# Edge convolutions of a graph network: a compare, a small product and a sum change places in VectorE's turn

## The edit

On VectorE, in the loop over both convolutions, three things move. The compare that makes the eighth tile's one-hot rows, with its wait for TensorE's additions, goes from behind the second product to behind the fourth. In convolution 0 the vectors' part of a supertile's second half goes from the end of its turn to the next turn, behind the first product; there the spreading of the first half now stands ahead of the splitting of the second. The low part of the first half goes ahead of the second half's sum, so that this sum is the last operation of a turn. No operation is added or taken out.

```diff
--- before.py
+++ after.py
@@ -1247,18 +1247,16 @@
                         dve.wait_ge(q_done[l], s * 2 + 2)
                     products_of(s, b, 0, first)
                     if prior:
+                        if l == 0:
+                            vectors(s - 1, 1 - b, 1)
+                        spread_half(s - 1, 1 - b, 0, first)
                         split_half(s - 1, 1 - b, 1, first)
-                        spread_half(s - 1, 1 - b, 0, first)
                     products_of(s, b, 1, first)
                     if prior:
                         low_half(s - 1, 1 - b, 1)
                     if not first:
                         dve.wait_ge(o_done[l], s * 2 - 2)
                     V.tensor_tensor(oh_h[:, b, :, :], bc(one_sup(src_h, s), NH), repeat(iota_f[:, 0:NH], 1, T),
-                                    ALU.is_equal).then_inc(l_done[l], 1)
-                    if not first:
-                        dve.wait_ge(sc_mm[l], s * T)
-                    V.tensor_scalar(oh5[:, b, AT, :], iota_f[:, 0:CW], src_v[:, bass.ds(s, 1), AT], None,
                                     ALU.is_equal).then_inc(l_done[l], 1)
                     reduce_half(s, b, 0, first)
                     dve.wait_ge(gl_in[p][b][1], n * 16 * (T // 2))
@@ -1272,16 +1270,20 @@
                         spread_half(s - 1, 1 - b, 1, first)
                     products_of(s, b, 3, first)
                     split_half(s, b, 0, first)
+                    if not first:
+                        dve.wait_ge(sc_mm[l], s * T)
+                    V.tensor_scalar(oh5[:, b, AT, :], iota_f[:, 0:CW], src_v[:, bass.ds(s, 1), AT], None,
+                                    ALU.is_equal).then_inc(l_done[l], 1)
+                    low_half(s, b, 0)
                     reduce_half(s, b, 1, first)
-                    low_half(s, b, 0)
-                    if l == 0:
-                        vectors(s, b, 1)
 
                 for b in range(2):
                     step(b, b, 1, True)
                 with dve.Fori(1, PAIRS) as i:
                     for b in range(2):
                         step(i * 2 + b, b, i + 1, False)
+                if l == 0:
+                    vectors(NSUP - 1, 1, 1)
                 split_half(NSUP - 1, 1, 1, False)
                 spread_half(NSUP - 1, 1, 0, False)
                 low_half(NSUP - 1, 1, 1)
```

## The computation

```python
src, dst = edge_index[0], edge_index[1]
rhat = edge_vec / (norm(edge_vec) + 1e-12);  sh1 = rhat * sqrt(3.0)
# convolution 0
w = relu(edge_attr @ w1 + b1) @ w2 + b2              # 100000 x 320
x = node_attr[dst]                                   # gathered rows
msg_s = einsum('ei,eij->ej', x, wa) * inv            # 16 values
msg_v = einsum('ei,eij,ec->ejc', x, wb, sh1) * inv   # 4 vectors of 3
out = seg_mean(concatenate([msg_s, msg_v]), src, N)  # 28 values a node
# norms, then convolution 1 with weights of its own
msg = (einsum('ei,eij->ej', s0[dst], wa)
       + einsum('eic,ec,eij->ej', v0[dst], sh1, wb) / sqrt(3.0)) / sqrt(20)
node1 = seg_mean(msg, src, N)
```

## The kernel as it stood

| | before |
|---|---|
| time, median of 3 runs (lowest to highest) | 3978.28 us (3973.54 to 3979.9) |
| time of the profiled execution / its span | 3965.43 us / 3963.6 us |
| busy share of the span: TensorE, VectorE, ScalarE, GpSimd | 86%, 83%, 73%, 71% |
| busy in 290 to 1350 us (about convolution 0): TensorE, VectorE, ScalarE, GpSimd | 1024.12, 969.23, 948.73, 789.08 of 1060 us |
| busy in 1500 to 2380 us (in convolution 1): the same | 832.54, 749.92, 848.30, 665.35 of 880 us |
| granted clock of TensorE in the two stretches | 0.99, 1.00 of full speed |

### One profiled run, no edit

The page is one execution under the profiler, slowest core; times in us unless marked ns, Lnnn a source line. Parts: engine busy times, 40 slices in busy tenths (PEclk is TensorE's granted clock), DMA queues, the critical chain, the costliest instruction groups (busy, mean ns, idle before and its releaser), DMA issues.

```text
span 3963.6 us, 106770 instructions
## 1 busy us (share of the span) xinstructions
PE 3424.5 (86%) x29290; PEld 2897.8 (73%) x29291; DVE 3300.3 (83%) x6445; ACT 2902.2 (73%) x3881; POOL 2802.3 (71%) x2743
## 2 busy tenths in 40 slices
PE   3569999999999699999999996888886888878887
PEld 3448888888888577777777776788885777757776
DVE  6789999999999688888888887888876788768886
ACT  2159999999999599999999994555432567746666
POOL 6557777777777477777777765777654777657774
PEclk9989999999999799999999997887777999989998
DMA  6011111111111321111111111111101222222221
GB/s 82 28 19 24 24 24 24 24 24 24 24 24 24 22 31 29 31 29 31 30 31 31 30 31 25 36 33 33 32 19 26 44 44 44 39 35 43 43 44 29
DMA packets 284087, 125.42 MB, mean 32 GB/s; under 512 B 178942, under 2 KB 258770, under 8 KB 284054
## 3 DMA queue, kind: packets, MB, share of 16 engines
q1 hardware_dynamic: 186838, 89.52, 9.7%
q0 software_dynamic: 83104, 29.07, 8.5%
q10 hardware_dynamic: 14112, 6.43, 0.7%
HBM read 123.01 MB, written 1.78 MB: 31 GB/s over the span
## 4 chain that ended last, share of the span: by engine, by line
PE 34%; POOL 24%; issue 22%; DVE 10%; DMA 3%; DVEq 3%; ACT 3%; ACTq 1%; POOLq 0%; SPq 0%
POOL gb L485 17%; PE ps L796 10%; PE ps L812 10%; POOL gb L475 7%; PE ps L919 4%; PE ps L867 2%; PE ps L802 2%; PE ps L710 2%; PE ps L935 1%; ACT rest L675 1%; DVE rest L1074 1%; DMA eat<-vtab 1%; DMA gb<-table,idx 1%; DVE xt L1184 1%; ACT rest L681 1%
## 5 line engine op out<-in xcount | busy, mean ns | idle before, releaser
L485 POOL DMA_INDIRECT gb<-table,idx x1568 | 1616.8, 1031 | 553.4 <-issue 450.0
L475 POOL DMA_INDIRECT gb<-table,idx x1029 | 1070.4, 1040 | 495.0 <-issue 443.9
L796 PE MATMUL ps<-big,oh 128*128 128x290 f32 (+1 forms) x7840 | 1266.6, 309 | 1.7 <-DVE big L1224 1.7
L796 PEld LDWEIGHTS ps<-big,oh 128*128 128x128 f32 x7840 | 1073.0, 191 | 124.5 <-DVE big L1224 2.2
L812 PE MATMUL ps<-w,ht 128*128 128x320 f32 x3136 | 1007.5, 444 | 106.1 <-DVE xt L1184 104.1
L586 ACT ACTIVATE oh<-iota_f,src_n 128x640 fp32r<-128x640 f32 x1372 | 1024.7, 815 | 0.0
L589 ACT ACTIVATE oh<-oh,ones 128x2560 fp32r<-128x2560 f32 (+1 forms) x392 | 849.5, 2167 | 12.8
L812 PEld LDWEIGHTS ps<-w,ht 128*128 128x128 f32 x3136 | 556.5, 191 | 366.8 <-DVE xt L1184 174.5
L1184 DVE TENSOR_TENSOR xt<-ps,gb 128x640 f32<-128x640 f32 x784 | 642.4, 820 | 77.6 <-PE ps L812 25.9
L1192 DVE TENSOR_REDUCE msg<-xt 128x80 f32<-128x1280 f32 (+1 forms) x392 | 580.4, 1481 | 0.0
L919 PE MATMUL ps<-tabb,oht 128*128 128x240 bf16 x4410 | 515.1, 276 | 47.4 <-DVE mk L1468 29.7
(11 more groups left out here) (228 smaller groups left out, 2899.9 us busy)
## 6 DMA issues: line engine op xcount, KB each, us to landing
gb<-table,idx POOLq DMA_INDIRECT x2597, 2.4
eat<-in_eat SPq DMA_DIRECT2D x196, 192.0 KB, 2.4
eat<-vtab SPq DMA_DIRECT2D x98, 160.0 KB
eat<-vtab SPq DMA_DIRECT2D x49, 288.0 KB
eat<-vtab SPq DMA_DIRECT2D x98, 128.0 KB
rest<-in_edge_attr ACTq DMA_DIRECT2D x98, 64.0 KB, 1.9
idx<-in_src SPq DMA_DIRECT2D x245, 4.0 KB
idx<-in_dst SPq DMA_DIRECT2D x196, 4.0 KB, 1.5
```

The costliest lines, as they stand in the source:

```text
L475: nc.gpsimd.indirect_dma_start(out=(gb if p == 2 else gr)[:, b, t, 0:tabw[p]], out_offset=None, in_=tabs[p], in_offset=bass.IndirectOffset ...
L485: nc.gpsimd.indirect_dma_start(out=gb[:, b, t, 0:tabw[p]], out_offset=None, in_=tabs[p], in_offset=bass.IndirectOffsetOnAxis(ap=idx[:, b, ...
L796: mm = nc.tensor.matmul(out, oh5[:, b, t, c * P:(c + 1) * P], big[:, b, t, 0:W], start=False, stop=False, skip_group_check=True)
```

## On the chip

New time over old: 1.0133, so slower.

| | before | after |
|---|---|---|
| time, median of 3 runs | 3978.28 us | 4027.65 us (4021.82 to 4031.2) |
| ratio, with its 95% interval | | 1.0133 (1.0111 to 1.0155) |
| span of the profiled execution | 3963.6 us | 4025.8 us |
| a turn of convolution 0, from 400 to 1300 us | 10.94 us | 11.90 us |
| a turn of convolution 1, from 1500 to 2300 us | 10.41 us | 10.14 us |

The kernel became slower by 1.3%. The turns are worked out as in the prediction, eight gathers or four products to a turn. Convolution 0 lost 0.96 us a turn, 94 us over 98 turns; convolution 1 gained 0.27 us a turn, 26 us. That leaves 68 us.

A forecast was written before the change was run, and what follows sets the result against it. Gathers were taken to pace convolution 1 and to bound convolution 0 at about 10.4 us a turn. Gains of 0.43 and 0.25 less 0.18 and 0.12 made 0.38 us a turn, 37 us: 3941 us, between 3924 and 3963.

The forecast's parts named there:

- 0.38 us a turn: Convolution 0: the summed gain forecast per turn, 0.43 + 0.25 - 0.18 - 0.12 us, making 37 us over 98 turns.
- The floor of the gathers: Convolution 0: the pace of convolution 1's gathers bounds the turn at about 10.4 us, so at most some 52 us gain.
- The weights' 0.43 us: Convolution 0, after the third product: TensorE's weights start 0.43 us late, and moving the compare removes that delay.
- the hidden layer fills that place: Rival, convolution 0: the weights' 0.43 us stay and the branch stays exposed; 29 us lost, 4007 us; slower had 0.06.
- an exposed branch: Loop's branch, 0.51 us before every second turn's first product: forecast hidden behind the 1.48 us sum, gaining 0.25 us a turn.
- The end and the start of the turn: Convolution 0: the end grows by 0.18 us, the start by about 0.12 us; hiding the branch gains 0.25 us a turn.
- The 0.12 us for the vectors' product at the start: Convolution 0: the vectors' product, moved behind the first product, adds about 0.12 us a turn there.

## Afterwards

### Why the prediction was wrong

Forecast were 3941 us, 37 us faster, from 0.38 us a turn in convolution 0, and nothing in convolution 1. Measured were 4027.65 us, 49 us slower.

**The main cause.** VectorE's spreading of the parts over the node groups, a product of two operands in SBUF of 1.36 us, held every gather that GpSimd started during it until about 0.82 us behind its end. Before the change the two spreadings of a turn stood 5.15 to 5.6 us apart, and eight gathers started in a turn. After it they stood 4.67 and 6.21 us apart at first and let only seven through in 10.88 us, though eight undisturbed gathers need but 10.0. After some twelve turns the gathers' lead was used up, VectorE waited for data 141.9 us in 900 us, and the turn was 11.90 us instead of 10.94. That is the gathers' own time: eight of 1.184 us with 0.305 us ahead of each. Two runs show that this is the cause: with the changed kernel's spreading replaced by a sum of the same 1.35 us that reads one operand (its results are then not those of the reference), the gathers fell from 1184 to 947 ns, the turn was 10.86 us and the time 3934.78 us, 0.8% faster than the kernel before; with the spreading kept and one gather of eight left out, the turn was 10.88 us and the time 3928.2 us, in one run. Those 0.8% come from convolution 1, with 10.05 us a turn instead of 10.41 in that run; the 0.38 us a turn that were forecast for convolution 0 did not come even there. The same replacement in the kernel before changed its time by 0.1% (3972.71 us, ratio 1.0008, 0.9996 to 1.0021), so there the held gathers had just kept up.

The Trainium skill states the rule on the page "SBUF — State Buffer", section "Who interferes with whom": a VectorE instruction with two SBUF inputs contends with a GpSimd instruction that reads SBUF, and a reduction on this chip never contends; the section "Summary: rules for kernel authors" adds that the second to issue is blocked until the first has finished. The trace agrees for a gather that comes second: from 400 to 1300 us all 151 gathers of the changed kernel that started inside a spreading ended 0.81 to 0.83 us behind its end, and none of the 227 that started under a sum took longer than 0.96 us. In the other direction nothing was held: a spreading that started while a gather ran took 1.36 us like any other. The page also infers that such a product does not stall the writing of a DMA's descriptors; the traces show that an indirect gather, whose list of rows lies in SBUF, is held as a whole, and no run tells which part of it waits.

**The floor of the gathers.** The prediction took 10.4 us a turn, the pace of the gathers in convolution 1, for a fixed floor that would leave 0.5 us to gain. This step failed. The pace is no property of the gathers: undisturbed they need 10.0 us a turn, and in convolution 0 after the change they needed 11.9. It depends on where VectorE's spreading and compare stand. The trace of before held the sign: in convolution 0 a gather took 1062 ns on average and single ones 1.41 and 1.56 us, against 0.94 us undisturbed.

**The weights' 0.43 us.** The prediction held that TensorE's weights before the fourth product started 0.43 us late because the third product was late, and that this wait would go. The third product did come earlier: 2.43 us behind the second instead of 3.32. But the fourth came 5.70 us behind the second in both kernels (803.41 to 809.11 before, 324.43 to 330.13 after), and VectorE waited 1.06 us for TensorE there. Ahead of these weights TensorE makes the hidden layer of the next supertile, and the weights' matmuls start 0.86 us behind its start in both traces (806.98 to 807.84, 327.99 to 328.85). The idle time before the weight load was no time in which TensorE had nothing to do. Of the kernel before, the second product, the hidden layer, the weights and the fourth product:

```profile
803.41 0.82 DVE L1184 TENSOR_TENSOR xt<-ps,gb 128x640 f32<-128x640 f32 x1
...
806.98 1.02 PE L802 MATMUL ps<-eat,w 128*128 128x512 f32 x2
...
807.84 1.24 PE L812 MATMUL ps<-w,ht 128*128 128x320 f32 x4
...
809.11 0.82 DVE L1184 TENSOR_TENSOR xt<-ps,gb 128x640 f32<-128x640 f32 x1 [0.17 <-PE ps L812]
```

The prediction named this as its rival (the hidden layer fills that place) and gave it too little weight. So this 0.43 us, the largest term of the 0.38 us a turn that were forecast, came to nothing. The 4007 us of that rival rest on an exposed branch as well, and the branch was hidden; the loss that was measured came from the gathers.

**The end and the start of the turn.** All but one of these terms came out about as forecast. The stretch from the fourth product to the next first one was forecast to grow by 0.18 us, less 0.5 us every second turn for the loop's branch. It is 2.93 us in every turn, where it was 3.21 us with the branch and about 2.74 us without. The 0.12 us for the vectors' product at the start did not show (2.25 us from the first to the second product, 2.26 us before). Without the weights' 0.43 us, VectorE and TensorE's own turn is 10.88 us instead of 10.94: 6 us in all, had the gathers kept up.

**The two parts alone.** With only the compare moved, the turns were 11.16 and 11.63 us, three and five gathers started between the spreadings, they kept up, and the time was 3978.71 us, 0.2% slower (ratio 1.0018, 1.0006 to 1.003). With only the vectors' product and the last sum moved, the turn began at 10.55 us, four and three gathers started between the spreadings, they fell behind after a dozen turns and the time was 4045.48 us, 1.9% slower; with the spreading replaced by the sum there too, the turn stayed at 10.55 us to the end and the time was 3939.76 us, 0.7% faster. So what costs is no single operation in a bad place. A turn that VectorE shortened, or whose two spreadings it moved out of step, let seven gathers through instead of eight.

**Convolution 1.** Nothing was forecast; it gained 0.27 us a turn, 26 us. It is paced by the gathers, as the prediction said, but their pace changed: one took 998 ns before and 965 after. With the compare alone moved one took 946 ns and the turn 10.0 us; with the compare put back it was 1002 ns. So it is the compare's place that did it. The traces tell how: from 1500 to 2300 us the spreading, here of 0.81 us, held 80 gathers before, 22 after, 1 with the compare alone moved and 83 with it put back. That this follows from where in VectorE's turn the gathers start, as in convolution 0, was not tried by itself.

### What to carry to other kernels

When GpSimd issues indirect gathers beside VectorE, look through the timeline for gathers that take longer than the shortest, and see which VectorE instruction ends at a fixed time before they do, here 0.82 us: that instruction may hold them, and one run without it tells. Count how many gathers fit between two such instructions; the count is a whole number, so a VectorE order that is shorter by a few per cent can let one fewer through in a turn and put the gathers on the path. And an idle weight load is not an idle TensorE: look at what its matmul row still does there.

### What the runs showed of the hardware that was not expected

A gather of 128 rows takes 0.94 us on GpSimd and the next starts 0.30 us later, in both convolutions. If it starts in a VectorE product of two SBUF operands (1.36 us), it ends 0.82 us behind that product's end, and took up to 2.15 us. A longer such product at the start of convolution 0 (240.03 us, 2.61 us long, in the changed kernel) held one gather for 2.44 us, again until 0.82 us behind its end. The compare with one SBUF operand (0.55 us) held 75 gathers of the changed kernel in the same way, by some 0.2 us in convolution 0. Under the sums of 1.35 and 1.48 us, and under the products with one operand in PSUM, no gather in 400 to 1300 us took longer than 0.96 us. A gather held in each turn also ties the gathers to VectorE's turn: the kernel with seven gathers ran at 10.88 us a turn with hardly any idle time of GpSimd beyond the 0.30 us, as the holding used up what was left.
